# The attention program of TensorE without its loop, and the two exponentials of a tile in the other order

**Profiler page.** One profiled execution on the slowest core, in us unless ns is written; L12 is line 12 of the kernel. 1 busy time (PEld: TensorE's weight loads), 2 busy tenths in 40 slices (PEclk: granted clock), 3 DMA queues, 4 the chain that ended last, 5 costly groups with the idle time before them and its releaser, 6 DMA issues.

```text
span 1634.2 us, 30760 instructions
## 1 busy us (share of the span) xinstructions
PE 1510.5 (92%) x8549; PEld 1170.3 (72%) x8550; DVE 1308.0 (80%) x2247; ACT 843.7 (52%) x1609; POOL 715.3 (44%) x930
## 2 busy tenths in 40 slices
PE   6789999999899899989989999996399999989997
PEld 4567878778687677767868778776377777755664
DVE  0999999999899989989989999994444444458877
ACT  3446666666566656556656666653154555522211
POOL 3334354655446545555554655545400000037775
PEclk9899999999999999999999999997599999999999
DMA  5001102012020120201202012022554444424444
GB/s 165 1 1 54 50 13 72 27 54 80 15 67 27 55 80 14 67 25 56 80 15 67 27 54 67 14 65 88 178 158 139 147 151 141 129 81 142 144 133 147
DMA packets 111593, 126.19 MB, mean 77 GB/s; under 512 B 10295, under 2 KB 103278, under 8 KB 111470
## 3 DMA queue, kind: packets, MB, share of 16 engines
q1 hardware_dynamic: 77230, 71.08, 14.3%
q0 software_dynamic: 12352, 33.59, 6.6%
q10 hardware_dynamic: 21888, 19.93, 3.6%
HBM read 78.42 MB, written 46.14 MB: 76 GB/s over the span
## 4 chain that ended last, share of the span: by engine, by line
PE 48%; issue 27%; DVE 20%; ACT 2%; POOL 2%; DVEq 1%; DMA 1%; SPq 0%; ACTq 0%; POOLq 0%
PE scoreP L1180 23%; DVE work L1003 6%; PE pvP L1270 6%; PE outP L1180 4%; PE pvP L1180 4%; DVE work L993 4%; DVE best L985 3%; PE turnP L1180 3%; DVE best L999 3%; PE turnP L1223 2%; PE turnP L1396 2%; POOL expert_in L559 1%; PE turnP L1264 1%; PE scoreP L1409 1%; PE turnP L1425 1%
## 5 line engine op out<-in xcount | busy, mean ns | idle before, releaser
L1270 PE MATMUL pvP<-probT,mem 128*128 128x128 f32 (+1 forms) x3328 | 427.0, 276 | 0.0
L1270 PEld LDWEIGHTS pvP<-probT,mem 128*128 128x128 f32 (+1 forms) x3328 | 405.1, 193 | 3.8 <-ACT probT L756 0.2
L1180 PE MATMUL scoreP<-memT,qT 128*128 128x512 f32 (+1 forms) x1024 | 363.9, 508 | 15.6 <-issue 13.9
L999 DVE MAX8 best<-work 128x8 f32<-128x1601 f32 x192 | 349.7, 1821 | 11.2 <-DVE work L993 3.0
L1003 DVE MATCH_REPLACE8 work<-best,work 128x1601 f32<-128x1601 f32 x192 | 347.6, 1811 | 0.4 <-issue 0.4
L568 POOL TENSOR_TENSOR work<-work 128x1024 f32<-128x1024 f32 (+1 forms) x128 | 220.2, 1741 | 215.7 <-ACT work L772 214.1
L1180 PEld LDWEIGHTS scoreP<-memT,qT 128*128 128x128 f32 x1024 | 191.3, 192 | 166.1 <-issue 142.5
L642 POOL DMA_INDIRECT work<-expert_out,gidx x128 | 126.3, 987 | 330.6 <-issue 311.1
L756 ACT ACTIVATE probT<-turnP 128x512 f32<-128x512 f32 (+1 forms) x256 | 124.8, 514 | 126.8 <-PE turnP L1264 126.7
L985 DVE MAX8 best<-work 128x8 f32<-128x1601 f32 x64 | 116.2, 1816 | 52.4 <-ACT work L733 52.4
L1079 DVE SCALAR_TENSOR_TENSOR xnT<-xnT,scoreP 128x128 f32<-128x128 f32 x144 | 41.4, 287 | 142.8 <-ACT xnT L822 142.8
(11 more groups left out here) (167 smaller groups left out, 2205.9 us busy)
## 6 DMA issues: line engine op xcount, KB each, us to landing
mem<-in_ctx_dram SPq DMA_DIRECT2D x16, 1536.0 KB
mem<-expert_in SPq DMA_DIRECT2D x144, 128.0 KB, 2.0
expert_out<-work ACTq DMA_DIRECT2D x144, 128.0 KB, 1.7
res<-in_x_dram SPq DMA_DIRECT2D x16, 512.0 KB, 7.0
out_dram<-res SPq DMA_DIRECT2D x15, 512.0 KB, 3.3
expert_in<-xn,slot_i POOLq DMA_INDIRECT x128, 2.4
memT<-in_L_ffn_Wd_dram SPq DMA_DIRECT2D x2, 1024.0 KB, 8.3
work<-expert_out,gidx POOLq DMA_INDIRECT x128, 2.8
```

Source lines behind the costliest of these rows:

```text
L999: nc.vector.max(b8, rest[:, q, :]).then_inc(s_topk, 1)
L1180: mm = pe.matmul(to, lhsT, rhs, start=(n == 0), stop=(n == len(terms) - 1))
L1270: mm = pe.matmul(pvP[:, h * P:(h + 1) * P], mem[0:rows(c), mq, c, h * P:(h + 1) * P], probT[0:rows(c), c, :], start=(c == 0), stop=(c == S ...
```

**Timings so far.**

| | before |
|---|---|
| median of three runs | 1634.15 us (1632.89 to 1635.14) |
| the profiled execution | 1635.94 us, span 1634.2 us |
| PE busy | 1510.5 us, 92% |
| PEld busy (weight loads, beside PE) | 1170.3 us, 72% |
| DVE busy | 1308.0 us, 80% |
| ACT busy | 843.7 us, 52% |
| POOL busy | 715.3 us, 44% |
| from 400 to 800 us: PE, DVE, ACT, POOL busy | 384.7, 377.3, 240.6, 210.5 us of 400 |
| from 400 to 800 us: granted TensorE clock | 0.98 of full speed |

**Task.**

```python
# x: 16 x 512 x 256, ctx_1024: 16 x 1601 x 256, all float32
x = x + xattn(layernorm(x), ctx_1024, top_k=32)     # one head, D = 256
x = x + moe(layernorm(x))                           # 16 experts, top 2, and a shared FFN

def xattn(query, mem_state, top_k):
    q, k, v = query @ Wq.T + bq, mem_state @ Wk.T + bk, mem_state @ Wv.T + bv
    scores = einsum('btd,bsd->bts', q, k) / sqrt(256)       # 512 x 1601 for each of 16
    vals, idx = top_k_of(scores, 32)                        # all others become -inf
    return einsum('bts,bsd->btd', softmax(masked), v) @ Wo.T + bo
```

**Change tried.** TensorE's attention program no longer goes through `walk`: all 72 steps are written out one behind the other, with constants in its waits. The programs of the other engines keep their loops. In ScalarE's step the exponential of the full scores now comes ahead of the one of `rest`; it has a wait of its own for the row's maximum, which VectorE makes early in the tile's search. In the last step of a batch (j == 3) it is now the exponential of `rest`, with that of the 32 best, which stands behind the first query copy and two context copies.

```diff
                 def exp_score():
                     if live(t, 1, NT):
                         q = (j - 1) % 2
+                        act.wait_ge(s_topk, t * TK - TK + 2)
                         nc.scalar.activation(prob, score[:, q, :], ACT.Exp, bias=negmax[:, q:q + 1]).then_inc(s_exp, 1)
...
                     beside(i)
-                exp_rest()
+                exp_score()
                 if j != 3:
-                    exp_score()
+                    exp_rest()
...
                         if i == 0:
-                            exp_score()
+                            exp_rest()
...
-            walk(pe, step, turn)
+
+            for t in range(NT + 2 * TPB):
+                step(t, t // TPB, t % TPB, t // TPB % 2)
```

**Estimate beforehand.** The prediction took VectorE to bound attention. Its terms, 21.5 us from TensorE's returns, minus 3 for the returns kept, plus 0.5 for the exponentials' order, made 19 us less, so 1615 us, between 1610 and 1626.

**Outcome.** Change in run time: -1.1%.

The changed kernel took 1615.64 us, the median of four runs (1614.59 to 1616.94), against 1634.64 us for the kernel before in the same job: 19.0 us less. The ratio is 0.9885, with a 95% interval of 0.9868 to 0.9902.

The account below looks back on a forecast made before the run.

Parts of the forecast that it names:

- VectorE's stops for the scores are TensorE's returns: In attention's steady part, VectorE's four long waits come from TensorE's loop returns; writing TensorE out saves up to 21.5 us.
- The late scores are 3.4 us of standing and 1.8 us of slower products: At a TensorE loop return, standing 3.44 us and products of 7.34 against 5.55 us make VectorE's 5.2 us delay.
- The returns that VectorE and ScalarE keep: Loop returns hidden behind TensorE's so far; would take back half a microsecond to one each, 2 to 4 us in all.
- The order of the exponentials: In ScalarE's step; next scores about half a microsecond earlier at a batch's end, counted as 0.5 us gain from early batches.
- The written-out program could run short of instructions: TensorE's straight program stalls 3.4 us each at eight places, making 1642 us; given little, slower by over 0.2%: 0.02.

**Why the prediction was right.**

The main cause of the gain: TensorE's loop had to go back to its start four times, and at each of these returns TensorE stood still for 3.3 to 3.6 us, and in the 4 us behind, its granted clock was 0.50 to 0.57. VectorE, which bounds attention, waited 5.2 to 5.8 us for the scores each time, 21.5 us in all. With TensorE written out and nothing else changed, these waits were gone, stops of 5.7 us in all stood in their place, and the kernel took 16.6 us less (ratio 0.9898, interval 0.9873 to 0.9922), against 19.0 us for the whole change.

The standing is in the branch that closes the loop. This line of the kernel before has that branch in TensorE's program, L350, five times (shortest, median and longest in ns, then the first and the last start in us): 83 ns where the loop ended, 3.5 to 3.8 us at the four returns. With TensorE written out the branch is gone.

```profile
L350 PEldq COMPARE_BRANCH  x5: 83/3638/3816, 429.6 to 977.3; - x5
```

Below, the search stretch is the time from the start of VectorE's first search to the start of its last tile's: 1058.1 us before, 1040.3 us with the whole change.

The steps of the prediction, which named 1615 us (measured 1615.64):

- VectorE's stops for the scores are TensorE's returns, up to 21.5 us: right. All four stops for the scores went. With TensorE looping over 32 steps with a single return, one came back at that place alone (4.26 us), and eight steps in the loop without a return took 132.95 us, as against 133.06 us written out.
- The late scores are 3.4 us of standing and 1.8 us of slower products: right. The slower products are the clock. In the kernel before the granted clock was 1.00, the level of 2.4 GHz, ahead of the third return, and 0.55 in the 3.8 us behind it, so nearly all of them at the level of 1.2 GHz. The windows (from:to, us; busy us of PE, PEld, DVE, ACT, POOL; granted clock; DMA share; GB/s):

```profile
692.00:702.00 10.00, 9.26 (x60) 6.97 (x60) 9.60 (x11) 7.34 (x12) 8.44 (x17) 1.00 0.00 0
704.00:707.70 3.70, 0.27 (x2) 0.08 (x1) 3.70 (x6) 2.58 (x6) 2.99 (x2) 1.00 0.02 4
707.70:711.50 3.80, 3.79 (x5) 1.62 (x6) 3.14 (x5) 0.00 (x0) 0.19 (x1) 0.55 0.02 6
711.50:715.00 3.50, 3.50 (x13) 2.13 (x12) 0.00 (x0) 1.11 (x1) 2.21 (x3) 1.00 0.11 40
```

- The returns that VectorE and ScalarE keep cost half a microsecond to one each, 3 us in the sum: too small, the term that was mis-sized. They cost 6.1 us, 1.42 to 1.61 us each, and all of it was VectorE's: with VectorE written out too, the stops went. In the kernel before they lay under the longer wait for the scores, but their size could be read there. At the third return VectorE's branch stands at 709.2 us and the first instruction of its next trip at 712.2 us, while its last piece of the old tile ends at 710.91 us, 1.3 us earlier (the loop's instructions, L350, and the timeline):

```profile
L350 DVEq COMPARE_BRANCH  x1: 63/63/63, 709.2 to 709.2; - x1
L350 DVEq FUSED_REGOPS  x1: 74/74/74, 712.2 to 712.2; - x1
710.63 0.28 DVE L959 TENSOR_REDUCE slot<-onehot 128x128 f32 x1
```

ScalarE's next trip begins 0.2 us after its branch there, GpSimd's 0.3 us. GpSimd's return, with 0.18 us of standing, was a bad guide to VectorE's.
- The order of the exponentials brings 0.5 us: too small as well. It took away a stop of 2.31 us at the first batch's end; with the old order and TensorE written out that stop was 1.47 us, so 0.8 us of it goes with the execution. With the loop kept, the order alone brought 2.9 us by the ratio. Beside the written-out TensorE it is worth less: the search stretch is 1041.5 us with the old order and 1040.3 us with the new one, 1.2 us.
- The written-out program could run short of instructions: no such stop showed. The trace does list 13 short ones of TensorE with no releaser between 255 and 1090 us, 11.2 us in all, ahead of the product of the expert ranks. They end where GpSimd's counts get ready: at 472 us the counts end at 472.08 and the product starts at 472.18. TensorE is further ahead now and waits there for the routing, and VectorE has no stop there. The timeline of the kernel after:

```profile
470.97 1.11 POOL L598 TENSOR_TENSOR cum<-cum,logit 128x16 f32<-128x16 f32 x4 [0.17 <-POOL logit L594]
...
472.18 0.41 PE L1181 MATMUL turnP<-logit,before 128*128 128x64 f32 x2 [1.27 <-issue]
```

The two mis-sized terms, 3.1 us too little loss and 1.8 us too little gain (0.8 us of it of the execution), nearly cancelled, and the start-up was 0.7 us and the time behind the last search 0.6 us shorter. The sum was closer than its terms deserved; that closeness is luck.

What goes on in a return is told by the packets of the instruction queues. Queue q8 changes with TensorE's program alone. Its whole count is first that of the kernel before, then that of the one after, then that of the one with a single return of TensorE's loop:

```profile
q8 instruction: 71, 1.16, 0.3%
```

```profile
q8 instruction: 61, 1.00, 0.3%
```

```profile
q8 instruction: 64, 1.05, 0.3%
```

Four returns cost 10 packets more than none, one return 3. With VectorE written out as well, the other queue, q14, went from 52 packets to 40. The loop saves no loading either: from its first return to its end (429.6 to 977.3 us, 32 steps) q8 had 36 packets, and the same steps written out (426.0 to 957.8 us) had 26. So the body is loaded anew on each trip, and a return costs two to three packets on top. One packet starts inside each of TensorE's four long branches. This is q8 in the third one, from 703.9 to 707.7 us:

```profile
q8 instruction: 1, 0.02, 2.0%
```

The Trainium skill, page "Runtime: NRT & Kernel Launch", section "Instruction fetch mechanics", says that code streams ahead in blocks of 16 KiB and that a taken branch outside the blocks at hand must wait for its target to be fetched. For TensorE the traces agree: 1.16 MB in 71 packets is 16.3 KB for each, and the packets fall with the returns. On q14 the packets are smaller, 0.43 MB in 52 or 8.3 KB for each, and there the measurement decides. That TensorE stands in the taken branch is read from the trace. That this fetch fills all of that time is argued from the counts and times of the packets; it was not measured by itself.

**What to carry to other kernels.**

Look at the moment where a hardware loop begins anew: an engine with a long body may stand there for microseconds with no releaser named, and TensorE may pay once more at a lower clock. Write out the engine whose return the bounding engine waits for. Then expect a smaller stop that lay hidden under the first. Don't size it from another engine's return: look up that engine's own branch and the first instruction behind it. Where one engine feeds both the next tile and the last one, put work ahead whose inputs are there early, and keep what must wait for the bounding engine behind the copies that feed it.

**What was not expected of the hardware.**

- The returns cost each engine its own amount: TensorE stood 3.2 to 3.6 us, VectorE 1.3 to 1.7 us after its last instruction, GpSimd 0.18 us. TensorE's branch took 3.5 to 3.8 us in the kernel before. From VectorE's branch to its next instruction it was 2.7 to 3.0 us, of which the old tile's work covered a part.
- In the 4 us behind each stop of 3.2 to 3.6 us at a return the granted clock was 0.50 to 0.66, and the products there took 7.09 to 8.30 us in place of 5.55. The long ones had the low clock longer: at the fourth return with only the order changed (8.30 us) it was 0.50 from 837.6 to 842 us and 0.87 in the 4 us behind, at the first return of the kernel before (8.07 us) 0.50 from 433.3 to 437.3 us and 0.87 in the 4 us behind. The page "TensorE: Matmul & The Clock Gate" of the Trainium skill, section "What's actually happening", has two levels, 1.2 and 2.4 GHz; the traces agree, with stretches at 0.50 and at 1.00 of full speed.
- Writing out VectorE's program took 6.1 us of stops away, and the search stretch became only 3.3 us shorter: the written-out steps had small stops of 0.24 to 0.45 us, each just ahead of a packet of instructions (the looped program has one of 0.35 us in each trip).
- With the same code, the time from the last tile's search to the end, most of it the experts' stage, differed by up to 5 us between the profiled executions (530.2 to 535.4 us), with a granted clock of 0.96 or 1.00 in the same window of two of them. A difference of that size in the total of a single run says nothing here.
